# A pointwise product in split fp32r instead of fp32, with transposes and convolution taps moved earlier

### What is the reference?

```python
xn = _layernorm(x)
# branch 1
y  = causal_dwconv_taps(rmsnorm(xn, conv_norm_g)) + b_dw     # 3 taps per channel
x1 = einsum('bld,ed->ble', y, w_pw) + b_pw + xn              # the pointwise product
x2 = min_gru(rmsnorm(x1, gru_norm_g), gru_w) + x1
s  = gelu(rmsnorm(x2, ff_norm_g) @ w1.T + b1) @ w2.T + b2 + x2
# branch 2, every operand through fp4_quant_dequant
h  = silu(fp4(xn) @ fp4(w_gate).T) * (fp4(xn) @ fp4(w_up).T)
g  = silu(fp4(h) @ fp4(w_down).T)
out = x + s * g
```

### What was edited?

The pointwise weights and y are each split into a high part and a remainder, and the product of each pair of tiles becomes three fp32r matmuls. y_hi shares its place with keep, y_lo its place with cand (as y does); the whole weights are loaded to a place beside w2_f. In the body TensorE does the xc transposes ahead of ff1 tile 0; ScalarE makes y behind the first gelu and y_hi ahead of the last two; VectorE does the taps ahead of the FP4 steps, and y_lo behind them. In the prologue ScalarE makes the high part of the weights behind y, and y_hi behind xq_hi.

```diff
-        pw = sb("pw", [P, KD, D])
+        pw_hi = sb("pw_hi", [P, KD, D], F32R)
+        pw_lo = sb("pw_lo", [P, KD, D], F32R)
...
-        keep = sb("keep", [P, KD, L])
+        keep, y_hi = shared_home(("keep", [P, KD, L], F32), ("y_hi", [P, KD, L], F32R))
-        cand = sb("cand", [P, KD, L])
+        cand, y_lo = shared_home(("cand", [P, KD, L], F32), ("y_lo", [P, KD, L], F32R))
...
+            def front_y_low(c):
+
+                for k in range(KD):
+                    dve.wait_ge(yhi_ready, KD * c + k + 1)
+                    V.tensor_tensor(y_lo[:, k, :], y[:, k, :], y_hi[:, k, :].bitcast(F32),
+                                    ALU.subtract).then_inc(ylo_ready, 1)
...
             front_taps(0)
+            dve.wait_ge(pwhi_ready, 1)
+            V.tensor_tensor(pw_lo[:], pw_f, pw_hi[:].bitcast(F32), ALU.subtract).then_inc(pwlo_ready, 1)
+            front_y_low(0)
             front_fp4_low(0)
...
                 if front:
+                    front_taps(c + 1)
                     front_fp4(c + 1)
-                    front_taps(c + 1)
+                    front_y_low(c + 1)
...
+            def front_y_high(c):
+
+                for k in range(KD):
+                    act.wait_ge(y_ready, KD * c + k + 1)
+                    act.wait_ge(pw_done, KD * c)
+                    act.wait_ge(x2_ready, KD * c)
+                    A.copy(y_hi[:, k, :], y[:, k, :]).then_inc(yhi_ready, 1)
...
             front_y(0)
+            act.wait_ge(ld_pw, 16)
+            A.copy(pw_hi[:], pw_f).then_inc(pwhi_ready, 1)
...
             front_xq(0)
+            act.wait_ge(wlo_ready, KD)
+            front_y_high(0)
...
-                for j in range(KF // 2):
+                gelus(c, (0,))
+                if front:
+                    front_y(c + 1)
+                gelus_high(c, (0,))
+                for j in range(1, KF // 2):
                     gelus(c, (j,))
                     gelus_high(c, (j,))
+                gelus(c, range(KF // 2, KF - 2))
                 if front:
-                    front_y(c + 1)
-                gelus(c, range(KF // 2, KF))
+                    front_y_high(c + 1)
+                gelus(c, range(KF - 2, KF))
...
                 for e in range(KD):
-                    pe.wait_ge(y_ready, KD * (c + 1))
+                    pe.wait_ge(yhi_ready, KD * (c + 1))
+                    pe.wait_ge(ylo_ready, KD * (c + 1))
...
-                        last = product(w_ps[:, e, :], pw[:, k, e * P:(e + 1) * P], y[:, k, :], False, k == KD - 1)
+                        last = product(w_ps[:, e, :], (pw_hi[:, k, e * P:(e + 1) * P], pw_lo[:, k, e * P:(e + 1) * P]),
+                                       (y_hi[:, k, :], y_lo[:, k, :]), False, k == KD - 1)
...
-                ff1(c, range(KF // 2))
-                if not tail:
-                    pe.wait_ge(dnlo_ready, KD)
                 if front:
                     if tail:
                         pe.wait_ge(sg_ready, T * c - 2)
                     front_xc(c + 1)
+                ff1(c, range(KF // 2))
+                if not tail:
+                    pe.wait_ge(dnlo_ready, KD)
                 ff1(c, range(KF // 2, KF))
```

More of the change, by code:

```diff
@@ L93, in mixed_recurrent_kernel @@
         ident = sb("ident", [P, P])
-        ones = sb("ones", [P, P])
+        ones = sb("ones", [P, 1])
         neg_half = sb("neg_half", [P, T])
@@ L144, in mixed_recurrent_kernel @@
         act1, act_lo = shared_home(("act1", [P, KF, L], F32), ("act_lo", [P, KF, L], F32R))
-        w2_f, act_hi = shared_home(("w2_f", [P, KF * D], F32), ("act_hi", [P, KF, L], F32R))
+        w2_f, act_hi = shared_home(("w2_f", [P, KF * D + KD * D], F32), ("act_hi", [P, KF, L], F32R))
         sl = sb("sl", [P, 2, HALF])
@@ L165, in mixed_recurrent_kernel @@
         dn_rows = flat_act1[:, KD * NF:KD * (NF + NI)].rearrange("p (k n) -> p k n", k=KD)
-        w2_f = w2_f[:].rearrange("p (a n) -> p a n", a=KD)
+        pw_f = w2_f[:, KF * D:KF * D + KD * D].rearrange("p (k n) -> p k n", k=KD)
+        w2_f = w2_f[:, 0:KF * D].rearrange("p (a n) -> p a n", a=KD)
         gru_f = keep[:, :, 0:2 * D]
@@ L200, in mixed_recurrent_kernel @@
         y_ready = sem("y_ready")
+        yhi_ready = sem("yhi_ready")
+        ylo_ready = sem("ylo_ready")
+        pwhi_ready = sem("pwhi_ready")
+        pwlo_ready = sem("pwlo_ready")
         xqhi_ready = sem("xqhi_ready")
@@ L688, in _ @@
             act.dma_start(ident[:], identity).then_inc(ld_const, 16)
-            act.dma_start(pw[:], pw_t.rearrange("(t p) n -> p t n", p=P)).then_inc(ld_pw, 16)
+            act.dma_start(pw_f, pw_t.rearrange("(t p) n -> p t n", p=P)).then_inc(ld_pw, 16)
             act.dma_start(gru_f, gru_t.rearrange("(t p) n -> p t n", p=P)).then_inc(ld_gru, 16)
@@ L927, in sum_squares @@
                 for t in range(T):
-                    last = M.matmul(bank[:, t:t + 1], sqs[:, t * P:(t + 1) * P], ones[:, 0:1],
+                    last = M.matmul(bank[:, t:t + 1], sqs[:, t * P:(t + 1) * P], ones[:],
                                     start=True, stop=True)
@@ L1004, in _ @@
                 front_transposes(0, xq, xq_ready, k, gu_ps[:, 1, k, :], xqt_done)
-            pe.wait_ge(ld_pw, 16)
+            pe.wait_ge(pwlo_ready, 1)
             pointwise(0)
```

### Where does the old version spend its time?

How to read it: one execution, slowest core, us unless ns; L and a number is a source line. 1 busy time by engine, 2 the same in 40 slices (tenths; PEclk the granted TensorE clock), 3 DMA queues, 4 the chain that set the end, 5 groups by cost and what they waited for, 6 DMA issues and landing times.

```text
span 1121.9 us, 17994 instructions
## 1 busy us (share of the span) xinstructions
PE 1057.3 (94%) x6818; PEld 961.4 (86%) x6818; DVE 932.6 (83%) x1702; ACT 603.7 (54%) x953; POOL 147.8 (13%) x124
## 2 busy tenths in 40 slices
PE   3276999999999999999999999999999999999987
PEld 2174898989989898999989899998989899898977
DVE  5957788998979889888988888888889989798855
ACT  4134556474655737465564746456564746557451
POOL 3101010110201011020202011020101102010010
PEclk9586999999999999999999999999999999999999
DMA  7000001010110101010010101001010100101010
GB/s 239 0 1 19 1 1 57 1 57 1 25 34 1 57 1 58 1 57 1 1 57 1 57 1 58 1 1 57 1 57 1 57 1 23 36 1 39 1 38 20
DMA packets 29364, 31.43 MB, mean 28 GB/s; under 512 B 1120, under 2 KB 28512, under 8 KB 29280
## 3 DMA queue, kind: packets, MB, share of 16 engines
q1 hardware_dynamic: 28448, 29.43, 8.5%
q10 hardware_dynamic: 832, 0.87, 0.2%
HBM read 21.90 MB, written 8.39 MB: 27 GB/s over the span
## 4 chain that ended last, share of the span: by engine, by line
PE 91%; DVE 6%; ACT 2%; issue 1%; DMA 0%; POOL 0%; ACTq 0%; DVEq 0%; POOLq 0%
PE gu_ps L881 46%; PE w_ps L881 32%; PE w_ps L945 4%; PE gu_ps L928 1%; PE w_ps L888 1%; PE w_ps L993 1%; PE w_ps L899 1%; PE gu_ps L888 1%; PE w_ps L928 1%; DVE q_y L398 1%; DVE q_amax L386 1%; PE w_ps L937 1%; PE gu_ps L937 1%; DVE hq L412 1%; DVE q_e L406 0%
## 5 line engine op out<-in xcount | busy, mean ns | idle before, releaser
L881 PE MATMUL gu_ps<-gu_hi,xq_hi 128*128 128x352 f32 x512 | 169.1, 330 | 1.0 <-DVE gu_lo L541 1.0
L881 PE MATMUL gu_ps<-gu_lo,xq_hi 128*128 128x352 f32 x512 | 166.9, 326 | 0.0
L881 PE MATMUL gu_ps<-gu_hi,xq_lo 128*128 128x352 f32 x512 | 166.6, 325 | 0.0
L881 PE MATMUL w_ps<-w_hi,act_hi 128*128 128x256 f32 x480 | 139.6, 291 | 0.0
L881 PE MATMUL w_ps<-w_hi,act_lo 128*128 128x256 f32 x480 | 134.6, 280 | 0.0
L881 PE MATMUL w_ps<-w_lo,act_hi 128*128 128x256 f32 x480 | 134.6, 280 | 0.0
L475 DVE TENSOR_TENSOR hid<-sl,gu_ps 128x704 f32<-128x704 f32 x64 | 56.8, 887 | 83.3 <-PE gu_ps L881 82.8
L881 PE MATMUL w_ps<-dn_hi,hqt_hi 128*128 128x256 f32 x384 | 116.5, 304 | 0.0
L768 ACT ACTIVATE g<-w_ps 128x256 f32<-128x256 f32 x64 | 24.6, 385 | 170.0 <-PE w_ps L881 169.9
L346 POOL TENSOR_TENSOR inv_rms<-ss_row,neg_half 128x4 f32<-128x4 f32 x32 | 40.7, 1270 | 550.2 <-DVE ss_row L508 550.2
L881 PE MATMUL w_ps<-dn_lo,hqt_hi 128*128 128x256 f32 x384 | 108.1, 281 | 0.0
(11 more groups left out here) (127 smaller groups left out, 2635.2 us busy)
## 6 DMA issues: line engine op xcount, KB each, us to landing
x_in<-x_dram SPq DMA_DIRECT2D x16, 512.0 KB, 5.9
x_res<-x_dram SPq DMA_DIRECT2D x16, 512.0 KB, 5.2
out_dram<-o SPq DMA_DIRECT2D x15, 512.0 KB, 3.4
act<-w_t_dram SPq DMA_DIRECT2D x1, 1024.0 KB, 11.8
w_f<-w_t_dram SPq DMA_DIRECT2D x1, 1024.0 KB, 14.3
act<-w_down_dram SPq DMA_DIRECT2D x1, 704.0 KB, 9.8
hid<-w_gate_dram SPq DMA_DIRECT2D x1, 640.0 KB, 6.3
hid<-w_up_dram SPq DMA_DIRECT2D x1, 640.0 KB, 9.3
```

The source lines that it names most:

```text
L881: done = M.matmul(psum, l, r, start=first and i == 0, stop=last and i == len(terms) - 1)
```

### How fast was the old version?

| what | value |
|---|---|
| time, median of 3 (lowest to highest) | 1121.58 us (1121.17 to 1121.89) |
| the profiled execution, and its span | 1123.78 us, 1121.9 us |
| busy: PE, DVE, ACT, POOL | 94%, 83%, 54%, 13% |
| chain that ended last | PE 91%, DVE 6%, ACT 2% |
| busy in 419 to 486 us (67.00): PE, DVE, ACT, POOL | 67.00, 57.55, 36.79, 9.34 us |
| granted TensorE clock, mean | 0.974 |
| distance of ff1 matmul starts (fp32r, 512 columns), 500.51 to 500.74 us | 0.23 us |
| two remainders of 128x512 on DVE (xq_lo, at 508.90) | 1.28 us |
| GpSimd's output sum of a row (at 495.84) | 2.40 us |
| FP4 steps of row 0 in the prologue, 10.80 to 16.47 us | 5.67 us |
| TensorE's waits: for hq in the prologue, 6 times | 21.8 us |

### What was predicted before the run?

TensorE was taken to bound the kernel (91% of the chain). A 0.7 us wait less 0.47 saved loses about 0.24 a row, 3.6 us over 15 rows; with 2.5 in the prologue, 6 us: 1127.6 us, range 1120 to 1134.

### Did it help?

Slower: a run takes 1.4% more time than it did.

The changed kernel takes 1137.49 us, the median of 4 runs (1135.34 to 1138.78). The kernel before took 1121.38 us in the same comparison (4 runs, 1121.01 to 1121.89). The ratio is 1.0141, with a 95% interval of 1.0124 to 1.0159. The forecast had the direction, but 6 us where 16 were measured, and the time lies above the upper end of its range, 1134 us.

What follows compares the result with a forecast made beforehand.

Steps and rivals of the forecast that it cites:

- The split saves TensorE time: Pointwise product on TensorE: six fp32r matmuls replace four fp32 passes per half, saving 0.47 us a batch row.
- 0.09 for the switch: TensorE in each half of the product: about 0.09 us added for going from transposes to fp32r matmuls.
- The moved xc transposes cost nothing: TensorE in the body: moving the xc transposes moves their cost and saves nothing.
- the product 0.7 us late: Pointwise product in each row: TensorE waits 0.7 us for VectorE's y remainders, which end at 508.1 against 507.41.
- VectorE's standstill: VectorE ahead of the taps in each row: idle some 2.5 us until y, behind the first gelu, is ready.
- The chain from y on: VectorE in each row after y: taps 2.89 us, FP4 5.67, y remainders 1.28, ending at 508.1.
- The prologue costs 2.5 us: Prologue: y remainders wait for the high parts and delay the weight quantisation TensorE waits for, about 2.5 us more.

### Why the prediction had the direction and missed the size

A "steady row" below is the mean distance between the xq transposes of two neighbouring batch rows, over the 14 distances from the second row's to the last row's. The kernel before had a median of 1121.38 us beside the changed kernel, and of 1123.41 us in the later comparison, to which the times of the three other kernels below belong.

The main cause of the measured outcome is the new order around y. VectorE was to do the taps ahead of the FP4 steps, but y, which the taps need, stood on ScalarE behind the first gelu, and so behind its table load and behind ff1 tile 0. VectorE stood still for 3.27 us in each row, and TensorE waited for the FP4 result, 16.4 us over the run. With that order alone, put into the kernel before, the kernel took 1141.94 us against 1123.41 (a steady row 65.78 us against 64.53). With the changed kernel and y moved ahead of the first gelu, one edit on ScalarE, it took 1114.14 us (a row 63.88, where the changed kernel has 65.49).

- **The split saves TensorE time: right, and more than said.** The prediction took 0.47 us off a row. With the split alone in the old order a steady row took 63.89 us against 64.53, 0.64 less, and the kernel 1114.28 us against 1123.41. A half of the product went from 2.16 to 1.84 us. The prediction had measured transposes from start to start, 0.44 us, and then added 0.09 for the switch; in the changed kernel the transposes take 0.35 from start to start and the slower first matmul 0.31 (514.73, 515.08, 515.39). The 0.44 thus held the switch already: 0.44 and 1.40 are the 1.84 measured, and the 0.09 was counted twice.
- **The moved xc transposes cost nothing: this step failed.** The prediction said that moving them "moves their cost and saves nothing", and took the start of the first gelu, 496.74, from the kernel before. But the gelu and its table load wait for ff1 tile 0 (before, its end at 495.36 fell together with the end of x2b, so no wait showed), and the transposes, 0.79 us and 0.08 for the slower matmul behind them, now stand ahead of that tile. Counted from the end of ff2's matmuls on TensorE (493.81 before, 497.68 after), the table load came at 1.63 us before and at 2.51 after: 0.88 later. Everything behind it shifted by as much: y, the taps, FP4, the y remainders, the product. The prediction had the product 0.7 us late. VectorE's standstill, said to be 2.5 us, was 3.27, and the product was 1.58 late: 507.41 - 493.81 = 13.60 us before, 512.86 - 497.68 = 15.18 after. The difference is this one term, and over 15 rows it is 13 us. The 0.88 is read from the traces: no run moved these transposes alone. But with y ahead of the gelu, and the transposes still moved, no wait was left and a row took 1.61 us less than in the changed kernel, so the transposes cost their 0.88 only through the gelu that y stood behind. The first and the last matmul of ff1 tile 0 and the table load in the kernel before:

```profile
493.81 0.39 PE L881 MATMUL gu_ps<-xs_hi,w_hi 128*128 128x512 f32 x1
...
494.97 0.39 PE L881 MATMUL gu_ps<-xs_hi,w_lo 128*128 128x512 f32 x1
```

```profile
494.01 1.34 ACT L784 ACTIVATE x2b<-x,cols 128x512 f32<-128x512 f32 x2 [2.79 <-PE w_ps L881]
495.44 1.28 ACT L791 ACT_TABLE_LOAD   x1
496.74 0.69 ACT L791 ACTIVATE act<-gu_ps,cols 128x512 f32<-128x512 f32 x1
```

- **The chain from y on: right in each length.** Taps 2.89 us were said and 2.89 measured (502.88 to 505.77). FP4 in 5.67 us without GpSimd's sum in its way, 5.66 measured (505.77 to 511.43), with the step that had been stretched to 1.38 us back at 0.20. The y remainders 1.28 said, 1.29 measured.
- **The prologue costs 2.5 us: mis-sized.** The gate product began at 57.09 us and not at 55.27, 1.8 later. But the next row's xq transposes came at 118.86 against 119.34 before, and in the two kernels that share this prologue and have no waits in the body, at 120.33 and 119.96. The delay left is 0.6 to 1.0 us in those, and nothing in the changed kernel. Kernels with the same prologue thus differ by 1.1 to 1.5 us at that place. The granted clock between 22 and 86 us doesn't explain it: it was 0.82 in the changed kernel and 0.73 before, and 0.84 in the latest of the others (120.33) against 0.71 in the earlier (119.96). So the 2.5 us were too much, and a finer figure isn't shown.
- **The sum.** A steady row: -0.64 for the split, +1.25 for the order, and +0.33 for the y remainders that now stand between the late FP4 and the product, gives +0.94. The traces show 65.49 - 64.53 = 0.96, and 0.96 x 14 = 13.4 us. The profiled spans differ by 1133.6 - 1121.9 = 11.7 us: 0.5 less up to the first of these transposes, and 1.3 less behind the last. The medians differ by 16.1, because the profiled execution of the changed kernel (1135.34 us) lies 2.15 under its median and that of the kernel before (1123.78) 2.40 above its own. Against 1123.41, the later median of the kernel before, the change costs 14.1 us. Where the slower executions of the changed kernel spend their 2 to 3 us more isn't known, since only one has a trace.

Two other causes fall: if the added casts and subtractions, or the prologue, had been the cause, the split alone and the kernel with y moved would have stayed slow, as both do all of that work. They were faster than the kernel before, ratios 0.9924 (0.9908 to 0.9941) and 0.9919 (0.9902 to 0.9936). The clock isn't the cause either: its mean was 0.982 in the changed kernel's profiled execution and 0.974 in that of the kernel before.

The Trainium skill says in "ScalarE: Activation LUTs", section "What ACT_TABLE_LOAD costs", that a load takes about 1.283 us and a switch about 2.66 us with a drain. The traces here agree on the load, 1.28 us. They show no drain of that size: with y moved ahead of the first gelu, y ended at 493.24, the load ran from 493.26, and the gelu started at 494.55, so the switch took 1.31 us. The measurement decides here; the sum above used the measured starts.

### What carries over to other kernels?

When work on a saturated engine is moved ahead of other work, find who waits for what it was put in front of, and follow that through every engine before calling the move free: here transposes that TensorE had to do anyway put a gelu, and with it y and all behind it, 0.88 us later in each row, 13 us in all. A start time read from the old trace is only good as long as nothing ahead of it has moved. Before two pieces on an in-order engine are swapped, ask when the input of the one that goes first can be there at the earliest, and by what it is made; here the cure was to move the maker of the input, one edit, and not to undo the swap. A change that bundles a saving and a new order should be timed in its two parts: here they were worth -9 and +18.5 us, some 5 us more came from the y remainders between the late FP4 and the product (0.33 us in 14 rows), and the whole hid the gain.

### What did the runs show of the hardware?

ScalarE's table load did not run ahead while the engine waited. In the changed kernel it started 0.08 us after the modelled end of the last matmul of ff1 tile 0 (500.11 to 500.19), after 0.98 us in which ScalarE did nothing. With y's activations ahead of that wait, the same stretch of ScalarE was used, and the load followed y at once (493.24 to 493.26); the tile was done by then, its last matmul having started at 492.41.

In the prologue VectorE's two y remainders met GpSimd's subtractions of the feed-forward weights. The timeline of DVE and of POOL in the changed kernel:

```profile
27.00 4.65 DVE L475 TENSOR_TENSOR y_lo<-cand,y_hi 128x512 fp32r<-128x512 f32 x2 [7.19 <-ACT y_hi L733]
31.57 1.28 DVE L481 TENSOR_TENSOR xq_lo<-gu_ps,xq_hi 128x512 fp32r<-128x512 f32 x2
```

```profile
23.71 4.65 POOL L364 TENSOR_TENSOR w_lo<-act,w_hi 128x1024 fp32r<-128x1024 f32 x2
28.32 5.56 POOL L364 TENSOR_TENSOR w_lo<-w_f,w_hi 128x1024 fp32r<-128x1024 f32 x2
```

The same pair of y_lo takes 1.29 us in the body, here 4.65; the second GpSimd pair took 4.66 us before and 5.56 here. Both took longer where they overlapped. The Trainium skill says in "SBUF — State Buffer", section "Who interferes with whom", that a VectorE instruction with two inputs in SBUF contends with a GpSimd instruction that reads SBUF; these rows agree with it, and none of them shows by what rule the time was shared. The xq remainders right behind, with one input in PSUM, took 1.28 us beside the same GpSimd pair, as in the body.

A small instruction was held up as well, once in each row's body. FP4's second step took 1.38 us before where GpSimd's output sum ran (495.84 to 498.24), and ended at 498.30, within 0.06 us of the sum's end. With the split alone in the old order it took 1.37 us and ended as close to the sum's end (495.24 and 495.19). In the changed kernel the sum ran from 499.69 to 502.09, while VectorE stood still, and the step took 0.20 us; with y moved ahead the taps ran beside the sum, and the step took 0.20 us too. So the new order gives VectorE back 1.2 us a row, which the wait for y outweighed.
